# Node chain: the softmax division done untransposed, with sums moved by transfers and inverted by GpSimd

**Trace summary.** How to read it: one execution, slowest core, us unless ns; L and a number is a source line. 1 busy time by engine, 2 the same in 40 slices (tenths; PEclk the granted TensorE clock), 3 DMA queues, 4 the chain that set the end, 5 groups by cost and what they waited for, 6 DMA issues and landing times.

```text
span 3798.0 us, 76821 instructions
## 1 busy us (share of the span) xinstructions
PE 3505.4 (92%) x22284; PEld 1580.5 (42%) x22284; DVE 2880.3 (76%) x5857; ACT 2720.7 (72%) x4962; POOL 1429.4 (38%) x1236
## 2 busy tenths in 40 slices
PE   3898988989649999999999999999999999999997
PEld 2555555555424333333333333333333333333333
DVE  3656566566337888888788888878888888888884
ACT  1655555555416888888788888878888888888886
POOL 2333333333233333345433334543343444333432
PEclk9999999999857999999899999999999999999999
DMA  1000000000134443443334444443433444434331
GB/s 29 9 17 10 17 12 14 17 10 16 32 49 60 61 68 60 62 73 66 68 61 68 60 62 73 69 69 60 66 61 61 73 74 68 65 60 64 60 61 35
DMA packets 165189, 191.85 MB, mean 51 GB/s; under 512 B 34672, under 2 KB 89200, under 8 KB 164736
## 3 DMA queue, kind: packets, MB, share of 16 engines
q1 hardware_dynamic: 150784, 184.45, 29.6%
q10 hardware_dynamic: 13952, 1.87, 0.3%
HBM read 23.66 MB, written 8.44 MB: 8 GB/s over the span
## 4 chain that ended last, share of the span: by engine, by line
PE 60%; DVE 4%; ACT 3%; issue 3%; POOL 1%; DMA 0%; ACTq 0%; DVEq 0%; SPq 0%; POOLq 0%
PE b_ps L1473 23%; PE b_ps L1502 18%; PE b_ps L1455 5%; PE b_ps L1546 3%; DVE b_mx L1258 3%; PE b_ps L1554 2%; PE b_ps L1540 2%; PE b_ps L1526 2%; PE b_ps L1533 2%; ACT b_nrows L1394 1%; ACT b_prob L1362 1%; PE b_ps L1510 1%; PE b_ps L1487 1%; ACT b_xi L1341 1%; DVE b_nm L1266 0%
## 5 line engine op out<-in xcount | busy, mean ns | idle before, releaser
L1258 DVE TENSOR_REDUCE b_mx<-b_ps 128x1 f32<-128x512 f32 x3072 | 1956.3, 684 | 341.2 <-PE b_ps L1473 316.2
L1362 ACT ACTIVATE b_prob<-b_ps 128x512 f32<-128x512 f32 x3072 | 1661.5, 595 | 310.4 <-PE b_ps L1487 300.9
L1473 PE MATMUL b_ps<-b_kst,b_qst 48*128 48x512 f32 x3072 | 1152.4, 455 | 39.8 <-DVE b_mx L1258 25.7
L1487 PE MATMUL b_ps<-b_qst,b_kst 50*128 50x512 f32 x3072 | 1150.5, 451 | 2.6 <-ACT b_prob L1362 2.6
L1473 PEld LDWEIGHTS b_ps<-b_kst,b_qst 48*128 48x128 f32 x3072 | 474.0, 188 | 910.6 <-DVE b_mx L1258 722.9
L1502 PE MATMUL b_ps<-b_prob,b_vaug 128*32 128x512 f32 x6144 | 829.3, 612 | 0.0
L1169 POOL TENSOR_TENSOR b_qp<-b_qf,b_splitter 128x512 f32<-128x512 f32 x96 | 100.0, 1041 | 1079.8 <-ACT b_qf L1378 1079.8
L1487 PEld LDWEIGHTS b_ps<-b_qst,b_kst 50*128 50x128 f32 x3072 | 476.5, 186 | 20.3 <-ACT b_prob L1362 14.3
L555 DVE TENSOR_TENSOR a_hidden<-a_ps,a_dec 128x512 f32<-128x512 f32 x256 | 174.8, 690 | 237.1 <-PE a_ps L753 136.1
L633 ACT ACTIVATE a_absd<-a_ps 128x512 f32<-128x512 f32 x256 | 152.5, 596 | 225.4 <-PE a_ps L742 203.7
L1502 PEld LDWEIGHTS b_ps<-b_prob,b_vaug 128*32 128x32 f32 x6144 | 121.3, 108 | 270.9 <-issue 178.8
(11 more groups left out here) (215 smaller groups left out, 4748.1 us busy)
## 6 DMA issues: line engine op xcount, KB each, us to landing
b_kst<-b_kp SPq DMA_DIRECT2D x576, 128.0 KB, 4.4
b_qst<-b_qp SPq DMA_DIRECT2D x576, 128.0 KB, 4.3
a_x<-in_x SPq DMA_DIRECT2D x16, 256.0 KB, 3.0
x_mid<-a_xn SPq DMA_DIRECT2D x16, 256.0 KB, 2.3
b_xi<-x_mid SPq DMA_DIRECT2D x16, 256.0 KB, 2.8
b_xo<-x_mid SPq DMA_DIRECT2D x16, 256.0 KB, 2.7
out<-b_hx SPq DMA_DIRECT2D x16, 256.0 KB, 2.3
a_modb<-mod_rows SPq DMA_DIRECT2D x16, 192.0 KB, 3.4
```

The source lines that it names most:

```text
L1258: ve.tensor_reduce(mx[s % 2][:, k // CH, k % CH:k % CH + 1], s1_bank[(PAIRS * s + k) % SRING], AX.X, ALU.max).then_inc(max_done.sem, 1)
L1362: ac.activation(prob[n % PRING][:, k % 4, :], s2_bank[(PAIRS * s + k) % SRING], ACT.Exp).then_inc(exp_done.sem, 1)
L1473: pe.matmul(s1_bank[(PAIRS * s + k) % SRING], qst[s % RING][rows, h % 4, c * P:(c + 1) * P].bitcast(FP32R), kst[s % RING][rows, h % 4, :]. ...
L1487: pe.matmul(s2_bank[(PAIRS * s + k) % SRING], kst[s % RING][rows, j, c * P:(c + 1) * P].bitcast(FP32R), qst[s % RING][rows, j, :].bitcast( ...
```

**Old kernel.**

| | before |
|---|---|
| median of three runs | 3799.9 us (3798.93 to 3812.18) |
| profiled execution | 3799.78 us, its span 3798.0 us |
| TensorE (PE) busy | 3505.4 us, 92% |
| VectorE (DVE) busy | 2880.3 us, 76% |
| ScalarE (ACT) busy | 2720.7 us, 72% |
| GpSimd (POOL) busy | 1429.4 us, 38% |
| mean granted TensorE clock | 0.963 |

**Computes.**

```python
def _mha(q, k, v, wq, wk, wv, wo):          # d = 128, H = 8 heads of dh = 16
    ...
    scores = jnp.einsum('bqhd,bkhd->bhqk', qh, kh) / jnp.sqrt(jnp.asarray(dh, q.dtype))
    attn = jax.nn.softmax(scores, axis=-1)
    ctx = jnp.einsum('bhqk,bkhd->bqhd', attn, vh).reshape(B, S, d)
    return ctx @ wo
...
for c in range(NUM_NOD):                    # 6 nodes
    nsrc = min(c + 1, MAX_PREV)
    ...
    q = ew[c, 0] * (nodes[in_q] @ We[eq] + be[eq])
    k = ew[c, 1] * (nodes[in_k] @ We[ek] + be[ek])
    v = ew[c, 2] * (nodes[in_v] @ We[ev] + be[ev])
    o = _mha(q, k, v, Wq[c], Wk[c], Wv[c], Wo[c])
    nodes[c] = act_w[c] * o + q
```

**Modification.** The stationary tile of the values has, for each of four head pairs, 16 columns of one group's head, 16 of ones and 16 of the other group's head, so that group 0 leaves values above sums and group 1 sums above values in each 32 partitions. Four transfers put the sums of group 0, and four those of group 1, beside each other in `dens`; four more put the values of group 1 into the free rows of `ctxu0`. GpSimd raises `dens` to the power -1, VectorE multiplies it with `ctxu0`, and the product goes straight into the output projection, whose rows (and the columns of the value weights) are set in that order once, before the chain. The turns, the reciprocals and the copy of the turned context are gone.

```diff
@@ -850,7 +850,7 @@
...
         edge_q = sb("wq", [P, NODES, D])
-        wkd = sb("wkd", [P, NODES, D])
+        wkd, wvd = sb("wkd", [P, NODES, D]), sb("wvd", [P, NODES, D])
         bv = sb("bv", [P, NODES])
...
@@ -858,7 +858,7 @@
...
         block = ctx.enter_context(nc.Block())
-        ALL = 16 * (8 + 3 * NODES)
+        ALL = 16 * (7 + MH + 3 * NODES)
 
...
@@ -869,7 +869,9 @@
...
                 load(sync, edge[:, 1, c, :], a["We"][edges[2]])
-            load(sync, wo[:], a["Wo"].rearrange("c m n -> m c n"))
+            for g in range(MG):
+                for j in range(4):
+                    load(sync, wo[32 * j + DH * g:32 * j + DH * (g + 1)], a["Wo"].rearrange("c m n -> m c n")[64 * g + DH * j:64 * g + DH * (j + 1)])
             M.start(sync)
...
@@ -895,7 +897,7 @@
...
             pe.wait_ge(V.sem[0], V.at("turned", 0))
-            heads = [wkd[:], wkv[:, 1]]
+            heads = [wkd[:], wvd[:]]
             for k in range(2):
...
@@ -916,7 +918,8 @@
...
                 for dst, src in ((w["wq"], edge_q), (wkd, wkv[:, 0])):
-                    ins = ve.tensor_copy(dst[:, c, :].rearrange("p (g d j) -> p g d j", g=MG, j=4), src[:, c, :].rearrange("p (g j d) -> p g d j", g=MG, j=4))
+                    ve.tensor_copy(dst[:, c, :].rearrange("p (g d j) -> p g d j", g=MG, j=4), src[:, c, :].rearrange("p (g j d) -> p g d j", g=MG, j=4))
+                ins = ve.tensor_copy(wvd[:, c, :].rearrange("p (j g d) -> p g j d", g=MG, j=4), wkv[:, 1, c, :].rearrange("p (g j d) -> p g j d", g=MG, j=4))
             ins.then_inc(V.sig(0, "ordered"), 1)
...
@@ -974,7 +977,7 @@
...
         gain, shift = sb("gain", [P, 1, D]), sb("shift", [P, 1, D])
-        minus_half, splitter, spare = sb("minus_half", [P, CH, 1]), sb("splitter", [P, 1]), sb("spare", [P, 1])
+        minus_one, minus_half, splitter, spare = sb("minus_one", [P, 1]), sb("minus_half", [P, CH, 1]), sb("splitter", [P, 1]), sb("spare", [P, 1])
 
...
@@ -988,15 +991,14 @@
...
         qst, kst = ([sb(f"{n}{i}", [P, 4, T]) for i in range(RING)] for n in ("qst", "kst"))
-        vaug = [sb(f"vaug{i}", [P, CH, MH, 2 * DH]) for i in range(RING)]
+        vaug = [sb(f"vaug{i}", [P, CH, 4, 3 * DH]) for i in range(RING)]
         mx = [sb(f"mx{i}", [P, MH, CH]) for i in range(2)]
...
         ctxu = [sb(f"ctxu{g}", [P, T]) for g in range(MG)]
-        rden = sb("rden", [P, CH, 4, 1])
-        ctxn, ctxT = sb("ctxn", [P, CH, D]), sb("ctxT", [P, T])
+        dens, ctxn = sb("dens", [P, T]), sb("ctxn", [P, T])
         ps = ctx.enter_context(nc.psum_tensor("b_ps", [P, 8, T], FP32))
...
@@ -1027,8 +1029,8 @@
...
         s2_done, exp_done, pv_done = count("s2_done", PAIRS), count("exp_done", PAIRS, ahead=2 * SLOTS), count("pv_done", UNITS)
-        ctx_out, ctx_turned, den_inv, ctx_norm = (count(n, MG) for n in ("ctx_out", "ctx_turned", "den_inv", "ctx_norm"))
-        ctx_back, ctxT_ready, o_raw, node_ready = (count(n, 1) for n in ("ctx_back", "ctxT_ready", "o_raw", "node_ready"))
+        ctx_out, den_moved, ctx_moved = count("ctx_out", MG), count("den_moved", 4, by=16), count("ctx_moved", 8, by=16)
+        den_inv, ctx_norm, o_raw, node_ready = (count(n, 1) for n in ("den_inv", "ctx_norm", "o_raw", "node_ready"))
         N_CONST = 16 * 3
...
@@ -1097,6 +1099,20 @@
...
 
+            def move_dens(it, s):
+                sync.wait_ge(ctx_out.sem, ctx_out.at(it, s, 0))
+                for j in range(4):
+                    sync.dma_start(dens[32 * j:32 * j + DH, :], ctxu[0][32 * j + DH:32 * j + 2 * DH, :]).then_inc(den_moved.sem, 16)
+
+            def move_context(it, s):
+                sync.wait_ge(ctx_out.sem, ctx_out.at(it, s, 1))
+                low, high = ([slice(32 * j + DH * i, 32 * j + DH * (i + 1)) for j in range(4)] for i in range(2))
+                for j in range(4):
+                    sync.dma_start(dens[high[j], :], ctxu[1][low[j], :]).then_inc(ctx_moved.sem, 16)
+                sync.wait_ge(den_moved.sem, den_moved.at(it, s, 3))
+                for j in range(4):
+                    sync.dma_start(ctxu[0][high[j], :], ctxu[1][high[j], :]).then_inc(ctx_moved.sem, 16)
+
             def load(it, n):
...
@@ -1120,12 +1136,16 @@
...
                     stack(it, t + 2, qp, Q_PART, q_split, qst, q_stacked)
+                if ended(t, valid):
+                    move_context(it, t - 1)
                 if valid(t + 1):
...
                     stack(it, t + 3, kp, K_PART, k_split, kst, k_stacked)
+                if valid(t):
+                    move_dens(it, t)
                 if valid(t + 1):
...
@@ -1138,6 +1158,7 @@
...
             gp.memset(minus_half[:], -0.5)
+            gp.memset(minus_one[:], -1.0)
             for i in range(RING):
...
@@ -1175,6 +1196,10 @@
...
                 gp.tensor_tensor(p[:, 1, :], whole[:], p[:, 0, :], ALU.subtract).then_inc(done.sem, 1)
+
+            def invert(it, s):
+                gp.wait_ge(ctx_moved.sem, ctx_moved.at(it, s, 7))
+                gp.tensor_tensor(dens[:], dens[:], minus_one[:].broadcast_to([P, T]), ALU.pow).then_inc(den_inv.sem, 1)
 
...
@@ -1199,6 +1224,8 @@
...
                     split(it, t + 3, k_ready, kf, kp, k_stacked, k_split)
+                if ended(t, valid):
+                    invert(it, t - 1)
                 if INPUT <= t < INPUT + LANES and valid(SLOTS):
...
@@ -1267,16 +1294,10 @@
...
 
-            def normalise(it, s, g):
-                ve.wait_ge(ctx_turned.sem, ctx_turned.at(it, s, g))
-                turned = misc.rearrange("p (c h w) -> p (c h) w", c=CH, h=4)
-                ve.reciprocal(rden[:].rearrange("p c h w -> p (c h) w"), turned[:, :, DH:DH + 1]).then_inc(den_inv.sem, 1)
-                ve.wait_ge(den_inv.sem, den_inv.at(it, s, g))
-                if g == 0:
-                    ve.wait_ge(ctx_back.sem, ctx_back.at(it, s - 1))
-                ve.tensor_tensor(ctxn[:, :, 64 * g:64 * g + 64].rearrange("p c (h d) -> p c h d", h=4),
-                                 misc.rearrange("p (c h w) -> p c h w", c=CH, h=4)[:, :, :, 0:DH],
-                                 rden[:].broadcast_to([P, CH, 4, DH]), ALU.mult).then_inc(ctx_norm.sem, 1)
+            def normalise(it, s):
+                ve.wait_ge(den_inv.sem, den_inv.at(it, s))
+                ve.wait_ge(o_raw.sem, o_raw.at(it, s - 1))
+                ve.tensor_tensor(ctxn[:], ctxu[0][:], dens[:], ALU.mult).then_inc(ctx_norm.sem, 1)
 
...
@@ -1311,10 +1332,8 @@
...
                             input_shift(it, LANES + t - INPUT)
-                    if hs == 2 and ended(t, valid):
-                        normalise(it, t - 1, 0)
-                    if hs == 4 and ended(t, valid):
-                        normalise(it, t - 1, 1)
+                    if hs == 6 and ended(t, valid):
+                        normalise(it, t - 1)
                     if hs == 8 and ended(t, valid):
...
@@ -1380,7 +1399,8 @@
...
                 ac.wait_ge(pv_done.sem, pv_done.at(it, s - RING, UNITS - 1))
-                ac.activation(vaug[s % RING][:, :, :, 0:DH], misc.rearrange("p (c h d) -> p c h d", c=CH, h=MH), ACT.Copy).then_inc(v_ready.sem, 1)
+                ac.activation(vaug[s % RING][:].rearrange("p c j (b d) -> p (c j) b d", b=3)[:, :, 0:3:2, :], misc.rearrange("p (n g d) -> p n g d", g=MG, d=DH),
+                              ACT.Copy).then_inc(v_ready.sem, 1)
 
...
@@ -1395,13 +1415,8 @@
...
                 ac.wait_ge(pv_done.sem, pv_done.at(it, s, CH * g + CH - 1))
-                ac.wait_ge(ctx_turned.sem, ctx_turned.at(it, s - 1, g))
+                ac.wait_ge(ctx_norm.sem, ctx_norm.at(it, s - 1))
                 ac.activation(ctxu[g][:], ctx_bank, ACT.Copy).then_inc(ctx_out.sem, 1)
-
-            def context_back(it, s):
-                ac.wait_ge(ctx_back.sem, ctx_back.at(it, s))
-                ac.wait_ge(o_raw.sem, o_raw.at(it, s - 1))
-                ac.activation(ctxT[:], misc, ACT.Copy).then_inc(ctxT_ready.sem, 1)
 
...
@@ -1415,8 +1430,6 @@
...
                         max_rows(it, t + 1, 0)
-                    if hs == 6 and ended(t, valid):
-                        context_back(it, t - 1)
                     if hs == 7 and INPUT + 1 <= t < INPUT + 1 + LANES and valid(SLOTS):
...
@@ -1499,7 +1512,7 @@
...
                 for j in range(4):
-                    ins = pe.matmul(ctx_bank[32 * j:32 * j + 32, :], vaug[s % RING][:, c, 4 * g + j, :], prob[(UNITS * s + u) % PRING][:, j, :],
+                    ins = pe.matmul(ctx_bank[32 * j:32 * j + 32, :], vaug[s % RING][:, c, j, DH * g:DH * g + 2 * DH], prob[(UNITS * s + u) % PRING][:, j, :],
                                     start=(c == 0), stop=(c == CH - 1))
...
@@ -1510,20 +1523,10 @@
...
 
-            def turn_context(it, s, g):
-                shared(it, ctx_norm, s, g)
-                pe.wait_ge(ctx_out.sem, ctx_out.at(it, s, g))
-                transposes(ctxu[g]).then_inc(ctx_turned.sem, 1)
-
-            def turn_back(it, s):
-                shared(it, ctxT_ready, s)
```

(13 more changed lines are left out.)

**After the run.** Slower: a run takes 216.6% more time than it did.

The changed kernel takes 12028.2 us (12019.96 to 12030.21, four runs) where the kernel before takes 3799.4 us. The ratio is 3.166, with a 95% interval of 3.160 to 3.172: 8229 us more, or 85.7 us in each of 96 slots.

A forecast was written before the change was run, and what follows sets the result against it. The prediction took TensorE to bound the kernel (busy 2165.0 of 2200 us). It summed 96 slots of 129 us (power about 106, other steps about 23) and 1266 us outside them to 13,650 us, range 3,620 to 14,200.

The forecast's parts named there:

- The price of an element: GpSimd's power: 1019 ns for four elements less about 190 ns gives 0.21 us an element, about 106 us for 512.
- The wait is serial: In each slot GpSimd's power of about 106 us is in series with about 23 us of other work, 129 us together.
- The 23 us: After the power, ten half steps of its slot and five of the next, about 23 us, before the next can start.
- The gap that was said to cover 3 us: GpSimd, free between key split and output projection, hides some 3 us; a 2.1 us power gives about 3650 us; faster: 0.31.
- What was to be gained: On TensorE, twelve transposes fewer save 2.0 us a slot, 190 us in 96 slots: 24.4 us a slot, about 3610 us.
- TensorE's clock: TensorE's clock, lower where it idles, may add a little to the 13,650 us; no size given.

**Why the prediction of a threefold slowdown held, and which of its terms did not.**

The main cause is the price of GpSimd's power: one of 512 elements a partition takes 81.92 us, and the 96 of them, one in each slot (the attention of one sequence at one node), are busy for 7864 us of a loss of 8229. With the power replaced by a product of the same size (1.04 us), the kernel took 4165.5 us instead of 12028.2. It is paid per element: with the power on half of the columns it took 41.12 us and the kernel 8107.3.

- **The price of an element.** The prediction took 1019 ns for four elements, took off 190 ns as what any instruction of four elements costs, and got 0.21 us an element and 106 us for 512. The mechanism was right and this term was mis-sized, by 24 us a slot. The part paid once is 0.32 us and an element 0.159 us, by the two sizes that ran (41.12 and 81.92 us). From four elements alone the two parts could not be separated. The Trainium skill, GPSIMD Engine Reference, Engine selection, sends an elementwise add, multiply or maximum of a tile to VectorE and puts such an operation with two inputs on GpSimd at about twice VectorE's time. The traces agree in direction for a product (1.04 us against 0.69); for the inversion the ratio measured here is 24 (81.92 us against 3.35 for a reciprocal on VectorE).
- **The wait is serial.** The prediction put the power in series with some 23 us of the slot. That it is in series held: taking half of the power away gave back 3921 us where the powers themselves lost 3917. The 23 us were mis-sized; it is 30.2 us. They were counted as half steps at the pace of a TensorE without transposes, and held neither the issues and the landing of the moved sums nor the lower clock (both below).
- **The gap that was said to cover 3 us.** The prediction held that a power of 2 us would hide in GpSimd's idle time and give 3650 us. This step failed. With a 1.04 us product in the same place the kernel took 4165.5 us, 9.7% more than before. It read when GpSimd was free and when the projection ran, and not when the moved sums could arrive. SyncE issues eight of their twelve transfers behind the six that stack the query parts, at about 0.6 us each, and those wait for GpSimd's query split, whose queries come from the node that the previous normalised context completes. So a ring of waits closes from slot to slot, 28.6 us long with the product and TensorE at full clock, where a slot took 26.4. With three transfers a slot instead of twelve the kernel took 3848.7 us, and in most slots VectorE no longer waited for the product. The Trainium skill, DMA: Bandwidth & Descriptors, Anatomy of one DMA, gives about 2.0 us of a transfer as fixed, whatever its size, for those issued by GpSimd. Here, issued by SyncE, the last 32 KB landed 2.2 us after the issue, a similar figure; in one slot of the changed kernel, the landing is 1.6 us of the ring after 8.9 us of issues.
- **What was to be gained.** The prediction held that without twelve transposes, 2.0 us of TensorE a slot, a slot would take 24.4 us and the kernel 3610. This step failed too. With the product and three transfers a slot, where neither the power nor the ring holds an ordinary slot up and the granted clock is 0.99 to 1.00, such a slot took 26.1 us against 26.3 before. In the chain that ended last, VectorE's maxima now take 7.5% of the slot, 2.0 us, where the transposes took 6.4%. The prediction took TensorE's work as the only limit of a slot. That VectorE's maxima are the next one is read from this chain; no run made them shorter.
- **TensorE's clock.** The prediction let a lower clock add a little. Over the whole run the mean granted clock fell from 0.963 to 0.635, and the projection after a power took 2.0 us for what takes 1.1 when TensorE has been running. From the end of the inversion to the start of the query split, the same stretch took 11.0 us in a slot of the product run with a granted clock of 1.00, 13.8 in the next slot with 0.75, and 13.2 in a slot of the changed kernel with 0.74. An estimate from these is some 2.3 us a slot, about 220 of the 8229 us; most of it is in the run with the product too, so the two runs cannot be subtracted to find it. With 68 products put in to keep TensorE awake it still stood idle for the last 24 us before each projection, and that took 2.07 us again, so the clock was not isolated by a run of its own.

The point forecast was 13,650 us and the kernel took 12,028. It came as near as that partly by luck: 24 us a slot too much for the power and 7 too little for the rest partly cancelled. That the time lies in the range says little, since 3,620 to 14,200 us holds nearly every outcome that was considered.

The account of the 8229 us: 7863 for the power against a product, of which 6523 are GpSimd's occupation (with the same power run beside the chain, its result read by nobody, the kernel took 10688.5 us) and 1340 the wait for its value; 366 for the moved sums' ring with the clock that falls in it, of which 317 go when nine of twelve transfers go. The last 49 us lie mostly in the slots around the three changes of round, which took 926 us in all against 875 before; which part of them is the landing of the three transfers that are left, and which the longer way through GpSimd, was not measured.

**What to carry to other kernels.**

Before a special function is widened on an engine, get its time at two sizes: a small operand shows fixed and per-element cost in one number, and here a factor of 128 in elements made 1.0 us into 82. When data is moved by transfers between two engines' steps, find the place of those issues in the issuing engine's queue and what the transfers ahead of them wait for; the idle time of the engine that consumes them says nothing about when they come. Ask what the result feeds: a step off the critical engine that closes a ring from slot to slot sets the slot's length, however little of any engine it uses. And work taken from the busiest engine comes back as time only down to what the next engine needs in the same steps: here 2.0 us of transposes gave 0.2 us.

**What the runs showed of the hardware beyond that.**

- GpSimd's power of 128x512 took the same time on both kinds of data in these runs: 81.915 to 81.937 us over 96 instructions on real sums of weights, and 81.92 us on a tile filled with one value. Four elements to -0.5 took 1.01 us, and the two sizes to -1 put four at 0.96.
- A reciprocal of 128x512 on VectorE takes 3.35 us, five times its product of the same size (0.69 us).
- With a power on GpSimd that nobody reads, VectorE's multiply of 128x512 took 1.50 us in the mean instead of 0.69 (its group in that run: 143.9 us in 96; the power and the multiply both start right after GpSimd's product). That the two engines hinder each other in SBUF is one reading of it; no run here tests it.
- TensorE's granted clock was 0.50 in the 2.9 us after 24 us of idle, though it had been 1.00 in the 58 us of products ahead of that idle time.
